# A first pass over NCHW frames: statistics, copies and sums over time moved between engines

**Profiler page.** One profiled execution on the slowest core, in us unless ns is written; L12 is line 12 of the kernel. 1 busy time (PEld: TensorE's weight loads), 2 busy tenths in 40 slices (PEclk: granted clock), 3 DMA queues, 4 the chain that ended last, 5 costly groups with the idle time before them and its releaser, 6 DMA issues.

```text
span 3771.1 us, 47035 instructions
## 1 busy us (share of the span) xinstructions
PE 3084.7 (82%) x12772; PEld 1628.9 (43%) x12772; DVE 3194.1 (85%) x2878; ACT 2055.4 (55%) x5885; POOL 1791.1 (47%) x1271
## 2 busy tenths in 40 slices
PE   5577887887887888888888886558898898888988
PEld 2234444444544444444444443324444444444444
DVE  6999999999999999999899899147777677776776
ACT  3666665666666666666566664034444544445443
POOL 2897787787787788688688688000000000000000
PEclk7688998998999899899988898779999999999999
DMA  3256665665665665666665663838999989999898
GB/s 107 97 190 193 180 211 186 177 216 186 189 207 188 196 195 197 194 195 195 185 213 170 200 210 116 233 113 338 358 356 360 367 346 352 358 362 371 341 360 327
DMA packets 234117, 899.06 MB, mean 238 GB/s; under 512 B 80408, under 2 KB 144712, under 8 KB 178376
## 3 DMA queue, kind: packets, MB, share of 16 engines
q1 hardware_dynamic: 233847, 896.16, 69.0%
HBM read 575.64 MB, written 320.43 MB: 238 GB/s over the span
## 4 chain that ended last, share of the span: by engine, by line
POOL 28%; issue 25%; DVE 19%; PE 17%; ACT 6%; DMA 2%; SPq 1%; POOLq 1%; DVEq 0%; ACTq 0%
POOL S L645 8%; PE PS L1192 7%; PE PS L1195 7%; POOL S L657 5%; DVE S L1042 4%; POOL S L667 4%; POOL S L653 4%; POOL S L650 3%; ACT S L784 3%; POOL S L666 3%; ACT S L802 3%; DVE S L972 2%; DVE S L945 2%; DVE S L406 2%; DVE S L410 1%
## 5 line engine op out<-in xcount | busy, mean ns | idle before, releaser
L1091 PE MATMUL PS<-S 120*128 120x392 f32 (+3 forms) x2304 | 868.3, 537 | 93.6 <-DMA S<-p_d 93.5
L645 POOL TENSOR_TENSOR S<-S 128x3136 f32<-128x3136 f32 x96 | 657.5, 6849 | 378.9 <-DVE S L942 373.0
L802 ACT ACTIVATE S<-PS,S 128x1344 f32<-128x1344 f32 (+1 forms) x384 | 455.5, 1220 | 665.1 <-PE PS L1195 661.6
L1116 PE MATMUL PS<-S 128*128 128x448 f32 x1792 | 734.4, 563 | 28.7 <-DMA S<-w_trw 16.3
L1192 PE MATMUL PS<-S 112*128 112x448 bf16 (+1 forms) x2688 | 678.7, 361 | 83.0 <-ACT S L802 82.3
L1042 DVE SCALAR_TENSOR_TENSOR S<-S 128x3136 f32<-128x3136 f32 x128 | 445.8, 3482 | 326.3 <-ACT S L802 326.3
L1195 PE MATMUL PS<-S 128*128 128x448 bf16 x2688 | 672.0, 358 | 0.0
L1091 PEld LDWEIGHTS PS<-S 120*128 120x128 f32 x2304 | 507.5, 226 | 371.5 <-issue 361.4
L1116 PEld LDWEIGHTS PS<-S 128*128 128x128 f32 x1792 | 348.1, 198 | 346.0 <-issue 326.4
L728 ACT ACTIVATE S<-S 128x56 bf16<-128x56 f32 x2048 | 480.0, 237 | 0.0
L945 DVE TENSOR_REDUCE S<-S 128x28 f32<-128x1568 f32 x256 | 444.4, 1777 | 0.0
(11 more groups left out here) (102 smaller groups left out, 3640.3 us busy)
## 6 DMA issues: line engine op xcount, KB each, us to landing
S<-x SPq DMA_DIRECT2D x256, 1568.0 KB, 9.1
out<-S SPq DMA_DIRECT2D x128, 1568.0 KB, 6.3
S<-p_d SPq DMA_DIRECT2D x768, 122.5 KB
p_d<-S SPq DMA_DIRECT2D x16, 3360.0 KB, 9.9
S<-p_d SPq DMA_DIRECT2D x192, 140.0 KB
z_d<-S SPq DMA_DIRECT2D x128, 196.0 KB, 9.0
S<-z_d SPq DMA_DIRECT2D x16, 1568.0 KB, 11.0
p_d<-S SPq DMA_DIRECT2D x16, 1344.0 KB, 13.7
```

The lines of the kernel that those rows point to most:

```text
L645: nc.gpsimd.tensor_tensor(TACC[:, 1], TACC[:, 1], v, ALU.add).then_inc(t_summed, 1)
L802: nc.scalar.activation(AB[:, j % 2, 3 * CH * gr:3 * CH * gr + nb * CH].rearrange("p (n c) -> p n c", c=CH), PS[:, bank:bank + nb, 0:CH], A ...
L1091: last = nc.tensor.matmul(dst, band_[:, tap, :], src, start=(number == 0), stop=(number == TAPS - 1), skip_group_check=True)
L1116: ins = nc.tensor.matmul(PS[:, HSUM + par, 0:HB], IDN, V[:, i % SLOTS, ch * CH:(ch + 1) * CH], start=(ch == 0), stop=(ch == CHUNKS - 1))
```

**Starting point.**

| what | value |
| --- | --- |
| median of 3 runs | 3770.5 us (3769.93 to 3772.81) |
| the profiled execution | 3772.92 us, its span 3771.1 us |
| busy over the span | PE 82%, DVE 85%, ACT 55%, POOL 47% |
| granted TensorE clock, mean | 0.905 |
| VectorE, copy of a tile at the first frame of a half (L928) | 2098 ns |
| VectorE, fold of the H sums, one of two (L951, 224 elements) | 562 ns |
| ScalarE, normalising one tile (L746, 3136 elements) | 2988 ns |
| GpSimd, sum over time, one tile (L645, 3136 elements) | 6852 ns |
| GpSimd, first sum along W (L653, 20 rows) | 1380 ns |

**Computes.**

```python
def _branch(x5, w, g, b, axis):
    y = jnp.moveaxis(x5, axis, 1)
    p = jnp.stack([y.max(axis=1), y.mean(axis=1)], axis=1)
    z = lax.conv_general_dilated(p, w, window_strides=(1, 1, 1), padding=[(1, 1), (1, 1), (1, 1)], ...)
    mu = z.mean()
    var = ((z - mu) ** 2).mean()
    z = (z - mu) * lax.rsqrt(var + EPS) * g + b
    return x5 * jnp.moveaxis(jax.nn.sigmoid(z), 1, axis)

x5 = x.reshape(B, T, c, h, w_)            # x = _gn(x), B = 8, T = 8
y1 = _branch(x5, w_str, gamma[0], beta[0], 2)   # pooled over channels
y2 = _branch(x5, w_sr, gamma[1], beta[1], 1)    # pooled over time
y3 = _branch(x5, w_trh, gamma[2], beta[2], 3)   # pooled over H
y4 = _branch(x5, w_trw, gamma[3], beta[3], 4)   # pooled over W
out = x + 0.25 * (y1 + y2 + y3 + y4)
```

**Modification.** The statistics of z of kind "2" move from VectorE (bn_stats) to ScalarE, as a copy and a square of the PSUM bank, each with an accumulated sum; the end of the pass makes mean and variance from the two sums. The first frame's copy into the maximum over time moves from VectorE to ScalarE. TensorE adds rows 0 to 15 of the frames of a half in two PSUM banks (TSUM), from which ScalarE copies them at the last frame; GpSimd's sum over time has the other 40 rows. GpSimd sums 28 instead of 20 rows along W, VectorE 12 instead of 20. The maximum over H is halved twice rather than three times, so its last step reads 14 rows instead of 7. The H sums go through PSUM in 14 matmuls of 224 columns instead of 7 of 448, in one bank instead of two, and VectorE folds 4 rows instead of 8.

```diff
@@ -32,7 +32,8 @@
 EPS_ = 1e-5
 SLOTS = 4
 ROWS = 4
-AROWS, PROWS = 16, 20
+AROWS, PROWS = 16, 28
+TROWS = 16
 DFROM = AROWS + PROWS
 
 
@@ -74,7 +75,7 @@
 
 CH = 8 * W
 CHUNKS = HW // CH
-HB = CH
+HB = CH // 2
 RINGH = 4
 
 
@@ -161,7 +162,8 @@
         CONST = take(2)
         GB = take(8)
         KG = take(24)
-        S2 = take(B, UNITS2, 6)
+        S2 = take(2, B, UNITS2)
+        S2M = take(4)
         S34 = take(2, B, UNITS34, 6)
         S1 = take(B, HALVES, 6)
         FIN = take(4, 4)
@@ -178,6 +180,7 @@
         WT = take(PROWS, W // 2)
         JUNK = take(HW, dt=BF16)
         JUNK2 = take(AROWS, W, dt=BF16)
+        JUNK3 = take(2, CB2 * N2, dt=BF16)
         P34 = take(HALVES, ROW34)
         IN2B = take(RING2, CB2 * IN2)
         IN34B = take(RING34, CB34 * IN34)
@@ -232,7 +235,7 @@
         Z1P = take4(3, ZC, dt=BF16)
 
         PS = ctx.enter_context(nc.psum_tensor("PS", [P, 8, 512], F32))
-        HSUM, CTR, SUMS, STAT, CONV = 0, 2, 4, 5, 6
+        HSUM, CTR, TSUM, SUMS, STAT, CONV = 0, 1, 2, 4, 5, 6
 
 
         consts_in = sem("consts_in")
...
@@ -351,6 +356,13 @@
         def q_of(kind, u):
             return units.index((kind, u))
 
+        by_dve = [unit for unit in units if unit[0] != "2"]
+        NSTAT = len(by_dve)
+
+        def stat_of(kind, u):
+
+            return by_dve.index((kind, u))
+
         def pooled(g, kind, t, branch):
             at_ = kind * PL34 + t % QO * PLANE34 + t // QO * SLOT34 + branch * W
             return P34[:, g, at_:at_ + W]
@@ -359,13 +371,13 @@
 
             return w % QO // 2 * (W // 2) + w // QO * 2 + w % 2
 
-        def split_rows(base, r, half):
-
-            return dims(base, r * W + half * 2, (QO * W, DOWN), (QO, ACROSS), (1, 2))
-
-        def plane(kind, r, half):
-
-            return dims(PLN, kind * PL2 + r * PLANE2 + half * W // 2, (W, DOWN), (2, ACROSS), (1, 2))
+        def split_rows(base, r, half, m=0):
+
+            return dims(base, (QO * m + r) * W + half * 2, (QO * W, DOWN - m), (QO, ACROSS), (1, 2))
+
+        def plane(kind, r, half, m=0):
+
+            return dims(PLN, kind * PL2 + r * PLANE2 + m * W + half * W // 2, (W, DOWN - m), (2, ACROSS), (1, 2))
 
         def half_of(line, half):
 
@@ -385,8 +397,9 @@
             eng.wait_ge(w_tree, 6 * n - 5)
             eng.wait_ge(t_summed, n)
             eng.wait_ge(maxed, n)
+            eng.wait_ge(t_maxed, n)
             eng.wait_ge(w_summed, n)
-            eng.wait_ge(c_summed, n)
+            eng.wait_ge(t_mm, n)
 
         def split_part(dve, e, g, number):
 
...
@@ -632,7 +646,7 @@
                 v = V[:, j % SLOTS, :]
                 k, n0 = 6 * n, not (first and j == 0)
                 rows = v[:, AROWS * W:DFROM * W].rearrange("p (h w) -> p h w", w=W)
-                eng.wait_ge(h_max, 3 * n + 3)
+                eng.wait_ge(h_max, 2 * n + 2)
                 if not (first and i == 2):
                     eng.wait_ge(sums_up, n)
                 if t == 0 and not first:
@@ -640,15 +654,17 @@
                 if n0 or t:
                     eng.wait_ge(t_summed, n)
                 if t == 0:
-                    nc.gpsimd.tensor_tensor(TACC[:, 1], v, dims(CONST, 0, (0, HW)), ALU.add).then_inc(t_summed, 1)
+                    nc.gpsimd.tensor_tensor(TACC[:, 1, TROWS * W:HW], v[:, TROWS * W:HW], dims(CONST, 0, (0, HW - TROWS * W)),
+                                            ALU.add).then_inc(t_summed, 1)
                 elif t < T - 1:
-                    nc.gpsimd.tensor_tensor(TACC[:, 1], TACC[:, 1], v, ALU.add).then_inc(t_summed, 1)
+                    nc.gpsimd.tensor_tensor(TACC[:, 1, TROWS * W:HW], TACC[:, 1, TROWS * W:HW], v[:, TROWS * W:HW],
+                                            ALU.add).then_inc(t_summed, 1)
                 else:
                     planes_free(eng, b if i >= 2 else b - 1, g, first)
                     for r in range(QO):
                         for half in range(2):
-                            ins = nc.gpsimd.tensor_tensor(plane(1, r, half), split_rows(TACC[:, 1], r, half),
-                                                          split_rows(v, r, half), ALU.add)
+                            ins = nc.gpsimd.tensor_tensor(plane(1, r, half, TROWS // QO), split_rows(TACC[:, 1], r, half, TROWS // QO),
+                                                          split_rows(v, r, half, TROWS // QO), ALU.add)
                     ins.then_inc(t_summed, 1)
                 nc.gpsimd.tensor_tensor(WT, rows[:, :, 0:W // 2], rows[:, :, W // 2:W], ALU.add).then_inc(w_tree, 1)
 
@@ -687,11 +703,15 @@
                 outs = {"2": z2_out, "34": z34_out, "1": z1_out}[kind]
                 per = COUNT[kind] // ring
                 act.wait_ge(outs[u % ring], (e * per + u // ring) * 16)
-                before = q_of(kind, u - ring) + 1 if u >= ring else 0
-                act.wait_ge(unit_stat, e * NU + before)
                 if kind == "2":
-                    dst, src = Z2B[:, u % RING2, :], src[:, 0:CB2 * N2]
-                elif kind == "34":
+                    src = src[:, 0:CB2 * N2]
+                    nc.scalar.activation(Z2B[:, u % RING2, :], src, ACT.Copy, accum_out=S2[:, 0, e, u:u + 1])
+                    nc.scalar.activation(JUNK3[:, q % 2, :], src, ACT.Square,
+                                         accum_out=S2[:, 1, e, u:u + 1]).then_inc(unit_out, 1)
+                    return
+                before = stat_of(kind, u - ring) + 1 if u >= ring else 0
+                act.wait_ge(unit_stat, e * NSTAT + before)
+                if kind == "34":
                     dst = Z34B[:, u % RING34, :].rearrange("p (k s n) -> p s k n", s=2, n=N34)
                     src = src[:, 0:CB34 * 2 * N34].rearrange("p (s k n) -> p s k n", s=2, n=N34)
                 else:
@@ -753,7 +773,7 @@
                     act.wait_ge(hs_mm, n + 1)
                     if not (first and i < RINGH):
                         act.wait_ge(h_fold, n - RINGH + 1)
-                    nc.scalar.activation(HS[:, i % RINGH, :], PS[:, HSUM + par, 0:HB], ACT.Copy,
+                    nc.scalar.activation(HS[:, i % RINGH, :], PS[:, HSUM, 0:HB], ACT.Copy,
                                          accum_out=SUM[:, par:par + 1]).then_inc(summed, 1)
                 rows(5, 7)
                 if not last:
@@ -767,6 +787,18 @@
                     nc.scalar.activation(JUNK, V[:, slot, :], ACT.Square, bias=RM[:, g0, 0, t0:t0 + 1],
                                          accum_out=SQ[:, par:par + 1]).then_inc(squared, 1)
                 rows(8, AROWS)
+                if tile_here and t2 == T - 1:
+                    act.wait_ge(t_mm, m2 + 1)
+                    planes_free(act, b if i >= 2 else b - 1, g2, first)
+                    for r in range(QO):
+                        for half in range(2):
+                            ins = nc.scalar.copy(dims(PLN, PL2 + r * PLANE2 + half * W // 2, (2 * W, 2), (W, 2), (2, ACROSS), (1, 2)),
+                                                 dims(PS[:, TSUM, :], r * W + half * 2, (512, 2), (QO * W, 2), (QO, ACROSS), (1, 2)))
+                    ins.then_inc(t_rows_up, 1)
+                if tile_here and t2 == 0:
+                    if not (first and j2 == 0):
+                        act.wait_ge(t_maxed, m2)
+                    nc.scalar.copy(TACC[:, 0], V[:, j2 % SLOTS, :]).then_inc(t_maxed, 1)
                 for e, q, kind, u in place(b, i, 0):
                     unit(e, q, kind, u)
                 if not last:
@@ -887,9 +919,7 @@
             def stat(e, q, kind, u):
 
                 dve.wait_ge(unit_out, e * NU + q + 1)
-                if kind == "2":
-                    ins = nc.vector.bn_stats(S2[:, e, u, :], Z2B[:, u % RING2, :])
-                elif kind == "34":
+                if kind == "34":
                     for s in range(2):
                         ins = nc.vector.bn_stats(S34[:, s, e, u, :], dims(Z34B[:, u % RING34, :], s * N34, (2 * N34, CB34), (1, N34)))
                 else:
@@ -922,24 +952,19 @@
                     if not (first and i == 2):
                         dve.wait_ge(maxes_up, m)
                     nc.vector.tensor_tensor(half, v[:, 0:HW // 2], rest, ALU.max).then_inc(h_max, 1)
-                    if t or not (first and j == 0):
+                    if t:
                         dve.wait_ge(t_maxed, m)
-                    if t == 0:
-                        nc.vector.tensor_copy(TACC[:, 0], v).then_inc(t_maxed, 1)
-                    elif t < T - 1:
+                    if 0 < t < T - 1:
                         nc.vector.tensor_tensor(TACC[:, 0], TACC[:, 0], v, ALU.max).then_inc(t_maxed, 1)
-                    else:
+                    elif t:
                         planes_free(dve, b if i >= 2 else b - 1, g, first)
                         for r in range(QO):
                             for half_ in range(2):
                                 ins = nc.vector.tensor_tensor(plane(0, r, half_), split_rows(TACC[:, 0], r, half_),
```

(45 more changed lines are left out.)

**Predicted.** VectorE sets the first pass's step and loses net about 1.3 us a tile, but TensorE limits the gain to 0.65 us: 128 times that is 83 us, from 3770.5 to about 3688 us, range 3625 to 3765.

**Outcome.** The edit saved 3.5% of the run time.

The changed kernel takes 3636.9 us (median of 4 runs, 3628.8 to 3640.9) against 3770.2 us before: 0.9645 times, with a 95% interval of 0.9623 to 0.9668, or 133 us less. The profiled execution took 3640.87 us, its span 3639.1 us. The time lies in the predicted range (3625 to 3765 us); the gain is 1.6 times the 82 us that the prediction came to.

A forecast was written before the change was run, and what follows sets the result against it.

The forecast's parts named there:

- What leaves VectorE: First pass, VectorE: statistics, third halving, sums over W and fold saved, longer maxima given back, net about 1.3 us a tile.
- the copy of every eighth tile: VectorE's 2.1 us copy goes to ScalarE, which becomes the longer one in that step, so nothing was counted.
- The maxima: VectorE's two maxima over H read 392 instead of 196 elements, estimated at 0.6 us more from 0.49 us each.
- what the fold saves: VectorE's fold of the sums over H halves from two times 0.56 us, an estimated saving of 0.35 us.
- TensorE halves the gain: First pass: TensorE needs nearly 16.8 us a tile at clock 0.91, so 0.65 us a tile counted rather than 1.3.
- The four new matmuls: TensorE, each tile: four more matmuls of 448 columns were to cost 1.57 us.
- GpSimd stays under the step: GpSimd loses more with its TACC add than it gains along W, so it does not set the step.
- The other side: TensorE's 16.8 us plus remaining waits for ScalarE make 18.0 us a tile, about 3796 us; chance of slower 0.13.

**Why the time lay in the range, and which step of the prediction failed.**

The main cause of the 133 us: VectorE, which set most steps of the first pass, has about 1.5 us a step less to do (busy 17.3 us before, 15.8 us after), and the sums that TensorE took from GpSimd let VectorE have it. Both are needed. With VectorE's work cut but the sum over time back on GpSimd the kernel took 3764.1 us, as before. With the 16 rows moved to TensorE but VectorE's work as it was before, it took 3740.5 us. With VectorE's work cut and the 16 rows summed by nobody, so that TensorE and ScalarE have no new work for them, it took 3621.4 us. With TensorE's sums kept but GpSimd adding all rows as well it took 3742.7 us.

- *What leaves VectorE.* The prediction had VectorE set the step and counted a net 1.3 us a tile less for it, without the copy of every eighth tile. That was right in sum: 0.53 us of statistics, 0.57 us of the third halving, 2 x 0.23 us of sums over W and 2 x 0.22 us of the fold go, 2 x 0.37 us of maxima over H come, 1.26 us net. The maxima were taken too low (0.6 instead of 0.73 us), what the fold saves too (0.35 instead of 0.44).
- *The step that failed: TensorE halves the gain.* The prediction put TensorE at nearly 16.8 us a tile at an unchanged granted clock and therefore counted 0.65 of the 1.3 us. Measured is 15.9 us, and the average step fell by 0.97 us. The four new matmuls (two in the code, each of which the profile shows as two) cost a little more than forecast (1.77 us in the timeline instead of 1.57). But they fill the stretch in which TensorE used to stand before the mean's matmul, and the granted clock of the first pass rose from 0.91 to 0.96, a mean over stretches at the two levels of 1.2 and 2.4 GHz. The twelve matmuls of one unit show it, in the timeline of the kernel before, after a wait of 2.82 us, and then in that of the changed kernel, after the sums over time (L1166) and no wait:

```profile
1011.93 0.59 PE L1141 MATMUL PS<-S 128*128 128x1 f32 x2 [2.82 <-ACT S L756]
...
1012.81 6.86 PE L1091 MATMUL PS<-S 120*128 120x392 f32 x12
```

```profile
1213.27 1.77 PE L1166 MATMUL PS<-S 128*128 128x448 f32 x4
...
1215.24 4.47 PE L1122 MATMUL PS<-S 120*128 120x392 f32 x12
```

  6.86 us become 4.47. This gave TensorE its room back, but it is not where the gain comes from: without the new matmuls the clock was 0.92 and the kernel some 15 us faster.
- *What did keep part of the gain.* VectorE's idle time grew from 0.66 to 1.20 us a step. Its waits for ScalarE's square root doubled, from 41.6 to 88.8 us in 1600 us. The steps at the turn of the loop and those two in which units wait for the pooled lines from DRAM took 63.0 us an entry before and 62.9 us after; the gain is in the other thirteen.
- *What was taken for free: GpSimd.* The prediction said that GpSimd stays under the step, and left it at that. By its unhindered durations it does, but GpSimd and VectorE's operations with two inputs hold each other up: in the run with the sum back on GpSimd three short sums of GpSimd took 7.95 instead of 2.06 us beside such operations, and VectorE's first halving 2046 instead of 1800 ns on average. The timeline of the changed kernel in one step, VectorE's operations with two inputs, then GpSimd's first and last work on the tile:

```profile
1204.50 1.79 DVE L954 TENSOR_TENSOR S<-S 128x1568 f32<-128x1568 f32 x1
1206.20 3.45 DVE L958 TENSOR_TENSOR S<-S 128x3136 f32<-128x3136 f32 x1
...
1209.58 1.00 DVE L967 TENSOR_TENSOR S<-S 128x784 f32<-128x784 f32 x1
...
1210.66 4.96 POOL L660 TENSOR_TENSOR S<-S 128x2240 f32<-128x2240 f32 x1 [0.91 <-DVE S L967]
...
1221.05 0.24 POOL L688 TENSOR_TENSOR S<-S 128x28 f32<-128x28 f32 x1 [0.44 <-POOL S L683]
```

  VectorE's part is 6.1 us (to 1210.58), GpSimd's 10.6 us (to 1221.29), and with a sum over all rows, 6.85 instead of 4.96 us, it would be 12.5 us, as an estimate. Together these are 16.7 and 18.6 us against a step of 16.36 us (the mean of the eleven ordinary steps). With the sum back on GpSimd both engines grew: GpSimd's busy share went from 64% to 90% of the stretch from 400 to 1200 us, and VectorE was busy 17.1 us a step again, 1.3 us more, which is what its operations with two inputs grew by. So it was luck that the time lay in the range: the same change took 1.9 us a tile from GpSimd's sum over time, to which the prediction gave no worth, and without that the kernel took 3764.1 us, at the range's upper end.
- *The copy at a half's first tile.* The prediction counted nothing for it, as ScalarE becomes the longer one there. In the steps that hold it this is right: with the copy back on VectorE they took 14.42 and 14.69 us, against 14.87 and 14.54 us. They did not become longer than before the change, though: they were 15.84 and 16.34 us. That kernel as a whole took 3672.1 us, 35 us more, mostly because VectorE's stop at the turn of the loop grew by about 4.3 us in each of the loop's turns.
- *The other side.* The prediction's way to a slower kernel, TensorE's work and its waits adding to 18.0 us a step, did not come: TensorE's wait for the mean fell from 211.3 to 52.6 us in 1600 us. Nor would 18.0 us have been a loss: the prediction took the step before as 17.8 us, from 90 tiles in 1600 us, but the average step was 17.99 us.

What stays open: why VectorE's stop at the turn of the loop, in which the profile shows nothing that it waits for, is 2.5 us before, 3.7 us after and 8 us with the copy or the statistics put back. It is not VectorE's code alone: in the kernel whose GpSimd adds all rows, and whose VectorE code is that of the changed kernel, the stop is 1.1 us. Code loading would fit the place. The Trainium skill, "Runtime: NRT & Kernel Launch", section "Instruction fetch mechanics", says that a taken branch to code outside the loaded window waits for a fetch of it. The stop does lie at the loop's turn, but no run here shows that it is this, nor what of the last 46 and 35 us a differently placed code would give back.

**What to carry to other kernels.**

Before work is taken from VectorE or given to GpSimd, add up a step's unhindered GpSimd time and VectorE's time in operations with two inputs. In this kernel a cut elsewhere on VectorE was eaten up by operations that grew when the sum came to 18.6 us against a step of 16.4 us, and was had when it came to 16.7 us. A move that seems to feed an idle engine may pay by what it takes from another; to see which, leave the moved work out altogether once, and once let both engines do it. When one part is put back in a looped program, compare the steps and not only the total, since the stop at the loop's turn differs from one variant to the next (here between 1 and 8 us a turn).

**What the runs showed of the hardware.**

- GpSimd's sums and VectorE's two-input operations hold each other up: three short sums of GpSimd took 7.95 instead of 2.06 us, across several operations of VectorE in a row, and VectorE's maximum of 98 elements took 1034 instead of 269 ns on average. VectorE's reductions kept their times (the maxima over H 857 against 854 ns). A copy of 3136 elements, with one input, took 2098 ns in the kernel before, beside sums of GpSimd, and 1801 ns with GpSimd's load lighter; that it belongs to the same kind was not tested by itself.
- A reduction over rows that lie 56 elements apart costs VectorE clearly more per element than one along a row: 112, 224 and 392 elements in 343, 562 and 854 ns, about 1.8 ns for each further element, against 1.0 ns along a row (336 and 560 elements in 493 and 726 ns).
